# Writing out all 32 images of a fused norm-and-convolution kernel instead of looping over most of them

## The edit

The loop is gone on all five engines. All 32 periods are written out, with the image number a constant of the program. The same operations are issued in the same order with the same counts; the counts, addresses and buffer numbers that came from a register are now constants. The two special cases of the first image and the three of the last ones stand as before.

```diff
-PER_LOOP = 6
...
-        def images_run(eng, period):
-
-            period(0, 0, True, True)
-            period(0, 1, True, True)
-            loops = (N - 2) // PER_LOOP - 1
-            with nc.Fori(0, loops, engines=bass.OrderedEngineSet([eng.engine]), hint_back_edge=True) as m:
-                for k in range(2, 2 + PER_LOOP):
-                    period(m, k, True, True)
-            for k in range(2 + PER_LOOP * loops, N):
-                period(0, k, k + 1 < N, k + 2 < N)
+        def images_run(period):
+            for i in range(N):
+                period(i, i + 1 < N, i + 2 < N)
...
-            def period(m, k, has_next, has_second):
-                i, b = m * PER_LOOP + k, k % 2
+            def period(i, has_next, has_second):
+                b = i % 2
...
-            def stage_free(m, k, s):
-
-                use = k * SUBS + s
-                wait(dve, stage_stored[use % STAGES], (m * (PER_LOOP * SUBS // STAGES) + use // STAGES) * 16)
+            def stage_free(i, s):
+
+                use = i * SUBS + s
+                wait(dve, stage_stored[use % STAGES], use // STAGES * 16)
```

More of the change, by code:

```diff
@@ L44, in fire_kernel @@
     assert RUN <= 512 and RUN % 2 == 0 and QC % 2 == 0 and QC + 10 * KC + 4 <= 512
-    assert N % 2 == 0 and (N - 2) % PER_LOOP == 0 and N >= 2 + PER_LOOP and SUBS * PER_LOOP % STAGES == 0
+    assert N % 2 == 0
     SUM, DIFF, UPPER, LOWER = range(PLANES)
@@ L244, in period @@
                                 load(i + 2, b, g, c)
-            images_run(sp, period)
+            images_run(period)
             for b in range(2):
@@ L403, in _ @@
             pe.wait_ge(weights_ready, 1 + PLANES)
-            images_run(pe, period)
+            images_run(period)
         @block.scalar
@@ L441, in round_rows, with keep_diff @@
                 act.activation(s_high[g][:, :], band_rows(g), ACT.Identity).then_inc(s_high_done, 1)
-            def keep_diff(m, k, s):
-                i = m * PER_LOOP + k
+            def keep_diff(i, s):
                 act.wait_ge(diff_done, i * SUBS + s + 1)
@@ L454, in relu1, with relu3 @@
                                bias=e_bias[:, c:c + 1]).then_inc(e1_relu, 1)
-            def relu3(m, k, s, t):
-                i, use = m * PER_LOOP + k, k * SUBS + s
+            def relu3(i, s, t):
+                use = i * SUBS + s
                 rows_of = of_parity(stage[use % STAGES][:, :, :], t)
@@ L466, in store1, with store3 @@
                 act.dma_start(out_v[i, :, c, :, g * BC:(g + 1) * BC], x_block(b, g, c)).then_inc(e1_stored[b][g][c], 16)
-            def store3(m, k, s):
-                i, use = m * PER_LOOP + k, k * SUBS + s
+            def store3(i, s):
+                use = i * SUBS + s
                 g, c = s // MC, s % MC
@@ L473, in store3, with period @@
                               stage[use % STAGES][:, :, :]).then_inc(stage_stored[use % STAGES], 16)
[L475 to L479, removed]
+            def period(i, has_next, has_second):
+                b = i % 2
+                if i > 0:
+                    relu3(i - 1, 3, 1)
+                keep_diff(i, 0)
                 relu1(i, 0)
@@ L482, in period @@
                 round_planes(i, 1, 1)
-                if k > 0:
-                    store3(m, k - 1, 3)
-                relu3(m, k, 0, 0)
+                if i > 0:
+                    store3(i - 1, 3)
+                relu3(i, 0, 0)
                 relu1(i, 1)
@@ L489, in period @@
                 relu1(i, 2)
-                relu3(m, k, 0, 1)
-                keep_diff(m, k, 1)
+                relu3(i, 0, 1)
+                keep_diff(i, 1)
                 store1(i, b, 0, 0)
                 relu1(i, 3)
-                store3(m, k, 0)
-                relu3(m, k, 1, 0)
+                store3(i, 0)
+                relu3(i, 1, 0)
                 relu1(i, 4)
-                relu3(m, k, 1, 1)
-                keep_diff(m, k, 2)
+                relu3(i, 1, 1)
+                keep_diff(i, 2)
                 store1(i, b, 0, 1)
@@ L504, in period @@
                 relu1(i, 6)
-                store3(m, k, 1)
+                store3(i, 1)
                 relu1(i, 7)
-                relu3(m, k, 2, 0)
+                relu3(i, 2, 0)
                 if has_next:
                     unload_squeeze(i + 1, 0)
-                relu3(m, k, 2, 1)
+                relu3(i, 2, 1)
                 store1(i, b, 1, 0)
@@ L515, in period @@
                 store1(i, b, 1, 1)
-                store3(m, k, 2)
+                store3(i, 2)
                 if has_next:
@@ L521, in period @@
                     round_planes(i + 1, 0, 0)
-                keep_diff(m, k, 3)
+                keep_diff(i, 3)
                 if has_next:
                     round_planes(i + 1, 0, 1)
-                relu3(m, k, 3, 0)
+                relu3(i, 3, 0)
                 if not has_next:
-                    relu3(m, k, 3, 1)
-                    store3(m, k, 3)
+                    relu3(i, 3, 1)
+                    store3(i, 3)
             root(0)
@@ L545, in _ @@
                 round_planes(0, 0, group)
-            images_run(act, period)
+            images_run(period)
         @block.gpsimd
@@ L559, in add1, with finish3 @@
                 pool.tensor_tensor(res, e1_kept[j % 2][:, :, :], res, ALU.add).then_inc(e1_out, 1)
-            def finish3(m, k, s, t):
-                i, b, use = m * PER_LOOP + k, k % 2, k * SUBS + s
+            def finish3(i, s, t):
+                b, use = i % 2, i * SUBS + s
                 g, c = s // MC, s % MC
@@ L567, in finish3, with period @@
                 pool.tensor_tensor(rows_of, rows_of, x_rows, ALU.add).then_inc(e3_out, 1)
[L569 to L572, removed]
+            def period(i, has_next, has_second):
+                b = i % 2
+                if i > 0:
+                    finish3(i - 1, 3, 1)
                 add1(i, b, 0)
-                finish3(m, k, 0, 0)
+                finish3(i, 0, 0)
                 add1(i, b, 1)
-                finish3(m, k, 0, 1)
+                finish3(i, 0, 1)
                 s_split_low(i, 1)
                 add1(i, b, 2)
-                finish3(m, k, 1, 0)
+                finish3(i, 1, 0)
                 add1(i, b, 3)
-                finish3(m, k, 1, 1)
+                finish3(i, 1, 1)
                 add1(i, b, 4)
@@ L584, in period @@
                 add1(i, b, 6)
-                finish3(m, k, 2, 0)
+                finish3(i, 2, 0)
                 add1(i, b, 7)
-                finish3(m, k, 2, 1)
+                finish3(i, 2, 1)
                 if has_next:
                     s_split_low(i + 1, 0)
-                finish3(m, k, 3, 0)
+                finish3(i, 3, 0)
                 if not has_next:
-                    finish3(m, k, 3, 1)
+                    finish3(i, 3, 1)
             for g in range(BANDS):
@@ L607, in _ @@
             s_split_low(0, 0)
-            images_run(pool, period)
+            images_run(period)
         @block.vector
@@ L685, in low, with base @@
                                   plane_rows(p_high[g], group).bitcast(F32), ALU.subtract).then_inc(p_low_done, 1)
-            def stage_free(m, k, s):
-                use = k * SUBS + s
-                wait(dve, stage_stored[use % STAGES], (m * (PER_LOOP * SUBS // STAGES) + use // STAGES) * 16)
-            def base(m, k, s):
-                i, block = m * PER_LOOP + k, stage[(k * SUBS + s) % STAGES][:, :, :]
+            def stage_free(i, s):
+                use = i * SUBS + s
+                wait(dve, stage_stored[use % STAGES], use // STAGES * 16)
+            def base(i, s):
+                block = stage[(i * SUBS + s) % STAGES][:, :, :]
                 dve.wait_ge(diff_kept, i * SUBS + s + 1)
-                stage_free(m, k, s)
+                stage_free(i, s)
                 dve.wait_ge(sum_done, i * len(FOUR) + FOUR.index(s) + 1)
@@ L701, in base, with add_even @@
                                   ALU.subtract).then_inc(base_done, 1)
-            def add_even(m, k, s):
-                i, block = m * PER_LOOP + k, stage[(k * SUBS + s) % STAGES][:, :, :]
+            def add_even(i, s):
+                block = stage[(i * SUBS + s) % STAGES][:, :, :]
                 if s in FOUR:
@@ L713, in add_even, with add_odd @@
                 dve.tensor_tensor(of_parity(block, 0), pixels(even_banks), other, ALU.add).then_inc(even_added, 1)
-            def add_odd(m, k, s):
-                i, block = m * PER_LOOP + k, stage[(k * SUBS + s) % STAGES][:, :, :]
+            def add_odd(i, s):
+                block = stage[(i * SUBS + s) % STAGES][:, :, :]
                 if s in FOUR:
@@ L722, in add_odd, with period @@
                                   ALU.add if s in FOUR else ALU.subtract).then_inc(odd_added, 1)
-            def period(m, k, has_next, has_second):
-                i, b = m * PER_LOOP + k, k % 2
-                first = k == 0
+            def period(i, has_next, has_second):
+                b = i % 2
```

(25 more changed lines are left out.)

## The program it belongs to

```python
def _gn(v, G=32, eps=1e-5):
    B_, C_, H_, W_ = v.shape
    g = v.reshape(B_, G, C_ // G, H_, W_)
    m = jnp.mean(g, axis=(2, 3, 4), keepdims=True)
    s = jnp.var(g, axis=(2, 3, 4), keepdims=True)
    return ((g - m) / jnp.sqrt(s + eps)).reshape(v.shape)

def _L0_conv_ref(x, squeeze_w, squeeze_b, expand1x1_w, expand1x1_b, expand3x3_w, expand3x3_b):
    s = jax.nn.relu(jnp.einsum('oc,nchw->nohw', squeeze_w, x) + squeeze_b[None, :, None, None])
    e1 = jax.nn.relu(jnp.einsum('oc,nchw->nohw', expand1x1_w, s) + expand1x1_b[None, :, None, None])
    e3 = jax.lax.conv_general_dilated(s, expand3x3_w, window_strides=(1, 1),
                                      padding=((1, 1), (1, 1)), ...)
    e3 = jax.nn.relu(e3 + expand3x3_b[None, :, None, None])
    return jnp.concatenate([e1, e3], axis=1)

x = x + _L0_conv_ref(_gn(x), ...)
```

## Baseline

| | |
|---|---|
| median of three runs | 1540.14 us (1539.99 to 1544.46) |
| profiled execution, its own time | 1542.65 us |
| its span in the profile | 1540.8 us |
| TensorE matmuls, busy | 1490.6 us, 97% of the span |
| VectorE, busy | 1236.4 us, 80% |
| ScalarE, busy | 816.9 us, 53% |
| GpSimd, busy | 1134.4 us, 74% |
| granted TensorE clock, mean of the execution | 0.994 |
| TensorE's share of the chain that ended last | 91% |
| memory traffic | 412.6 MB, 268 GB/s |
| instructions | 38179 |

### Profiler output for the unedited kernel

How to read it: one execution, slowest core, us unless ns; L and a number is a source line. 1 busy time by engine, 2 the same in 40 slices (tenths; PEclk the granted TensorE clock), 3 DMA queues, 4 the chain that set the end, 5 groups by cost and what they waited for, 6 DMA issues and landing times.

```text
span 1540.8 us, 38179 instructions
## 1 busy us (share of the span) xinstructions
PE 1490.6 (97%) x14592; PEld 1247.9 (81%) x14592; DVE 1236.4 (80%) x2277; ACT 816.9 (53%) x1062; POOL 1134.4 (74%) x589
## 2 busy tenths in 40 slices
PE   2799999999999999999999999999999999999997
PEld 1688889888889888889888889888889887888886
DVE  7787887887888888887887888888888887878852
ACT  1455555555555555555555555555555554555554
POOL 3477787777787777787777887777887776877777
PEclk9899999999999999999999999999999999999999
DMA  9377877778877777877788877778877788777734
GB/s 311 125 280 286 309 271 258 268 278 293 305 266 267 265 281 293 302 266 265 267 283 294 295 257 275 269 288 294 290 263 268 269 293 294 276 251 262 277 141 178
DMA packets 140614, 415.07 MB, mean 269 GB/s; under 512 B 8592, under 2 KB 8976, under 8 KB 140432
## 3 DMA queue, kind: packets, MB, share of 16 engines
q1 hardware_dynamic: 70800, 207.05, 40.1%
q10 hardware_dynamic: 69632, 205.54, 34.8%
HBM read 207.03 MB, written 205.52 MB: 268 GB/s over the span
## 4 chain that ended last, share of the span: by engine, by line
PE 91%; POOL 2%; DVE 2%; DMA 2%; issue 1%; SPq 1%; ACT 1%; POOLq 0%; ACTq 0%; DVEq 0%
PE odd L298 26%; PE squeeze L264 21%; PE even L298 19%; PE shared L298 13%; PE shared L319 6%; PE even L319 2%; PE odd L319 1%; PE squeeze L282 1%; POOL stage L567 1%; DMA image<-expand_w_dram 1%; DVE pieces L618 1%; POOL image L559 1%; DMA image<-x_dram 1%; PE squeeze L272 1%; PE squeeze L276 1%
## 5 line engine op out<-in xcount | busy, mean ns | idle before, releaser
L567 POOL TENSOR_TENSOR stage<-stage,image 128x784 f32<-128x784 f32 x256 | 515.6, 2014 | 287.9 <-ACT stage L461 287.9
L618 DVE BATCH_NORM_STATS2 pieces<-image 128x6 f32<-128x392 f32 x1024 | 497.0, 552 | 26.6 <-DMA image<-x_dram 26.0
L559 POOL TENSOR_TENSOR image<-e_kept,image 128x784 f32<-128x784 f32 x256 | 501.6, 1974 | 7.2 <-ACT e_kept L453 7.2
L461 ACT ACTIVATE stage<-stage,e_bias 128x784 f32<-128x784 f32 x256 | 243.2, 951 | 218.2 <-DVE stage L713 142.0
L264 PE MATMUL squeeze<-image,wsq 128*64 128x392 f32 x2048 | 345.3, 495 | 1.2 <-ACT rows L426 1.2
L264 PEld LDWEIGHTS squeeze<-image,wsq 128*64 128x64 f32 x2048 | 144.8, 138 | 180.8 <-issue 178.9
L298 PE MATMUL odd<-p_high,w_high 64*128 64x398 f32 x1536 | 269.9, 346 | 0.0
L298 PE MATMUL odd<-p_low,w_high 64*128 64x398 f32 x1536 | 266.3, 341 | 0.0
L298 PE MATMUL odd<-p_high,w_low 64*128 64x398 f32 x1536 | 265.9, 341 | 0.0
L453 ACT ACTIVATE e_kept<-shared,e_bias 128x784 f32<-128x784 f32 x160 | 146.6, 916 | 193.6 <-PE shared L319 166.5
L683 DVE TENSOR_TENSOR p_low<-planes,p_high 128x784 fp32r<-128x784 f32 x128 | 155.1, 1212 | 59.7 <-ACT p_high L433 58.3
(11 more groups left out here) (76 smaller groups left out, 2118.5 us busy)
## 6 DMA issues: line engine op xcount, KB each, us to landing
image<-x_dram SPq DMA_DIRECT2D x256, 784.0 KB, 7.5
out_dram<-image ACTq DMA_DIRECT2D x128, 784.0 KB, 5.7
out_dram<-stage ACTq DMA_DIRECT2D x128, 784.0 KB, 4.8
image<-expand_w_dram SPq DMA_DIRECT2D x2, 576.0 KB, 11.6
wsq_raw<-squeeze_w_dram SPq DMA_DIRECT2D x1, 128.0 KB, 12.8
image<-expand_w_dram SPq DMA_DIRECT2D x2, 64.0 KB, 12.1
averager<-group_mean_dram SPq DMA_DIRECT2D x1, 64.0 KB, 9.8
sq_bias_raw<-squeeze_b_dram SPq DMA_DIRECT2D x2, 0.2 KB, 9.5
```

The costliest lines, as they stand in the source:

```text
L461: act.activation(rows_of, rows_of, ACT.Relu, bias=e_bias[:, chunk:chunk + 1]).then_inc(e3_relu, 1)
L559: pool.tensor_tensor(res, e1_kept[j % 2][:, :, :], res, ALU.add).then_inc(e1_out, 1)
L567: pool.tensor_tensor(rows_of, rows_of, x_rows, ALU.add).then_inc(e3_out, 1)
L618: dve.bn_stats(pieces[:, k, 2 * q + h, :], images[b][:, k, h, q * QC:(q + 1) * QC]).then_inc(pieces_done, 1)
```

## Timing with the edit

The edit hardly moved the run time (-0.48%).

With all 32 images written out the kernel takes 1534.12 us, median of six runs (1533.80 to 1535.78); the kernel before took 1541.82 us in its six runs beside and before them (1539.99 to 1544.46). The measured ratio is 0.9952, with a 95% interval of 0.9939 to 0.9964 (the medians alone give 0.9950): faster by 0.5%. The runs also lie closer together, 2 us from end to end against 4.5 us.

A forecast was written before the change was run, and what follows sets the result against it. The prediction took TensorE to bound the kernel. To 1540.1 us it added 11.6 (12.7 us for 24 more straight images, less 1.1 us for the loop), giving about 1551 us, range 1537 to 1565.

The forecast's parts named there:

- What bounds it: Whole kernel: TensorE busy for all of an image's 46.27 us at full clock; only gaps put in or taken out move time.
- What the loop cost inside: In the loop: back edge and register values cost TensorE about 0.3 us a pass, 1.1 us in four passes, saved.
- Straight code loses 4.2 us in eight images: Written-out periods: late instructions on VectorE and ScalarE cost 4.2 us per eight images, so 24 more cost 12.7 us.
- a part of each gap reaches TensorE: Behind the loop: next squeeze's weights and next planes hang on VectorE (2.42 us gap) and ScalarE (3.45 us), so TensorE loses time.
- The other side: Late instructions belong to the loop's exit, straight code keeps up; 4.2 and 1.1 us go, giving 1535 us; faster: 0.13.

## Review

### Why the prediction was wrong

The prediction was slower, 1551 us in a range of 1537 to 1565. Measured was 1534.12 us, 0.5% faster, outside the range.

**The main cause.** More than half of what the kernel before lost, 4.6 us where the medians differ by 7.7, is lost behind the exit of its loop, and it comes from the loop's prefetch hint: one instruction a pass on each engine that announces the jump back to the head of the loop. VectorE and ScalarE execute it in the last pass too, where the jump isn't taken, and behind the exit each of them once stands still, for 2.42 and 3.45 us, waiting for nothing but its next instruction; TensorE, which is busy for 97% of the span, then waits for their results. With the six last looped images in a loop that runs once on these two engines, and all else written out, the kernel took 1542.78 us with the hint and 1534.87 us without it. Writing all images out takes the hint away with the loop: the five periods behind the old exit fell from 235.57 to 230.95 us. Another 3.0 us came from the looped code itself on these two engines, hint or not.

**What bounds it: right for the larger part.** The prediction said that TensorE is busy throughout and that only gaps put in or taken out can move the time. The matmuls, their number and the clock in the middle are the same in both kernels, and behind the exit the time moved by gaps. In the loop it moved by 3.0 us without any wait of TensorE in the trace: TensorE counts as busy for all of 1065.37 us before and all of 1062.41 us after.

**What the loop cost inside: right in kind, low in size, and laid on the wrong engine.** The prediction gave 0.3 us a pass, 1.1 us in all, to the back edge and the registers. The written-out kernel took 2.96 us less for the 23 periods of that stretch. The baseline was at fault: 46.27 us was taken for the plain cost of an image, but that row lay in the loop already. Written out, an image takes 46.19 us (1062.41 us for 23). And the cost isn't TensorE's. With the loop on TensorE alone the stretch took 1061.44 us and the kernel 1533.55 us; with the loop on VectorE and ScalarE alone it took 1066.71 us and the kernel 1543.60 us. Nor is it the back edge's: where these two engines had a loop that runs once, without a hint, five looped images took 231.81 us and five straight ones ahead of them 230.97. Which of the two engines carries it was not separated.

**Straight code loses 4.2 us in eight images: the step that failed.** The prediction saw the two gaps behind the loop, read them as late instructions, which the runs bear out, and then laid them on straight code as such, so that 24 more straight images would cost 12.7 us. They cost nothing: the 23 periods of the old loop took 1062.41 us written out against 1065.37. With all 32 images straight neither engine has any wait put down to issue. What the five periods had in common was not that they were written out, but that they followed an exit. The evidence was in the rows: the two straight images ahead of the loop lost nothing (92.45 us), and the prediction averaged them in, where they spoke against it. (Its sum, 1540.1 + 11.6, is 1551.7 us and not 1551; nothing hangs on that.) That a part of each gap reaches TensorE and that a later load is delayed was read rightly: TensorE stood for 3.3 us in the five periods, 0.9 of them behind a late load. With the loop cut in two, and so with two exits, gaps came up in the middle of the run as well (3.55 us on VectorE, 2.73 us on ScalarE, besides 3.64 us on VectorE behind the second exit) and the kernel took 1551.06 us.

**The other side: near in time, half right in cause.** As the strongest way to a faster kernel the prediction named, with a chance of 0.13, that the late instructions belong to the exit, that straight code keeps up, and that the kernel then takes 1535 us. Straight code does keep up. But the exit alone costs nothing: with the loop that runs once and has no hint, the five periods behind it took 231.08 us. That 1535 us lies within a microsecond of the result is in part luck: it takes 5.3 us off a median of three runs, 1540.14 us, where the six runs gave 1541.82 us and the change took off 7.7 us.

**Why the hint was there.** Without it the kernel with its loop on all engines took 1550.06 us against 1542.08. TensorE stood for 2.23, 2.87 and 2.80 us behind the three taken back edges, while the five periods behind the exit took 231.39 us. So the hint saves time at the back edges and pays some of it back at the exit. The Trainium skill, on the page "Runtime: NRT & Kernel Launch", section "Instruction fetch mechanics", says that a taken branch out of what is loaded makes the engine wait for a fetch, and that kernels for this reason prefer to be unrolled. The three gaps agree with that. The loop on TensorE alone, with hints, at 1533.55 us against 1534.12 us, shows that on that engine a hinted loop costs nothing here.

**What is shown and what is argued.** That the hint in a last pass causes VectorE's gap is shown, by two kernels that differ in it alone. In these ScalarE has no gap with the hint either; that its gap hangs on the hint rests on the kernel with its loop on all engines, where it goes when the hint goes. The hint also moves all code behind it by one instruction, and such a shift was not tried by itself. Against it speaks that a gap of over 1 us came behind the exit in all four kernels with a hinted loop on VectorE and ScalarE, and in none of the four others. That each gap is a fetch on demand is argued, from one packet of instructions in each of four gaps: VectorE's and ScalarE's in the kernel before (61 such packets in the whole run), VectorE's first one with the loop cut in two, and the one with the loop that runs once and has the hint. Each of these gaps ends 1.4 to 2.0 us after its packet. Why the hint leaves the code behind the exit unfetched, whether by taking its place or otherwise, was not tried.

### What to carry to other kernels

A hinted loop can have a price behind its exit, and not on the engine with the most instructions: here two short streams (2277 and 1062 operations) cost what the long one (14592 matmuls) did not, and no run tells why. Try the loop on each engine by itself. When a trace loses time in some stretch, compare it with every other stretch of the same kind before you scale the loss up: straight code ahead of the loop, straight code behind it, and code in it were three kinds here. And a unit cost has to be taken from the kind of stretch that the new kernel will consist of.

### What the runs showed of the hardware

- A gap on a helper engine can cost more than its length. 3.54 us on VectorE became 3.2 us of standing on TensorE, a spell of lowered clock (0.50 for 3 us), and 5.2 us of time; without the gap the clock stayed at 1.00. With the hint left out of the loop on all engines, TensorE stood for 2.23, 2.87 and 2.80 us at the back edges: behind the first the clock was 0.50 from 429 to 431 us, behind the third 0.50 from 992 to 994 us, and behind the second it stayed at 1.00. In the kernel before, gaps of 2.42 and 3.45 us made TensorE stand for 1.2 us at most at a time, its clock stayed at 1.00, and 4.6 us were lost.
- The gaps don't come at the exit itself but later: in the kernel before, the last looped period's squeeze begins at 1240.88 us, VectorE's gap ends at 1286.83 us, one period on, and ScalarE's at 1349.39 us, over two periods on.
- The instruction packets come in two sizes: 1.98 MB in 121 packets on q8, about 16 KB each, and 0.50 MB in 61 on q14, about 8 KB. The Trainium skill, on the page "Runtime: NRT & Kernel Launch", section "Instruction fetch mechanics", says that each engine's instruction memory is refilled in blocks of 16 KiB; the packets of q8 agree, those of q14 are half of that here, and the measurement decides.
- VectorE was busy for 885.39 us in the looped stretch and for 869.82 us in the same stretch written out, with the same 1633 operations; with the loop on TensorE alone it was 870.68 us. Its operations got longer in total when its own and ScalarE's streams held the loop. No run here tells why.
